# Attention probabilities split into fp16 halves before their transposition, which moves from TensorE to the DMA

**Profiler page.** How to read it: one execution, slowest core, us unless ns; L and a number is a source line. 1 busy time by engine, 2 the same in 40 slices (tenths; PEclk the granted TensorE clock), 3 DMA queues, 4 the chain that set the end, 5 groups by cost and what they waited for, 6 DMA issues and landing times.

```text
span 265.1 us, 6012 instructions
## 1 busy us (share of the span) xinstructions
PE 251.0 (95%) x1798; PEld 152.6 (58%) x1798; DVE 221.4 (84%) x552; ACT 179.9 (68%) x354; POOL 105.1 (40%) x140
## 2 busy tenths in 40 slices
PE   7779999989999999999999999999999999999992
PEld 2736344556556665565666666656567565665662
DVE  1799999878888888888887888977598999788785
ACT  2469799767877777778776777676656565665651
POOL 3550022235333534353343427247673970313311
PEclk9799999999999999999999999999999999999999
DMA  6960000100000000000000000000000000100001
GB/s 226 438 280 2 1 1 0 58 16 24 26 24 8 15 24 24 12 12 24 24 19 9 24 28 23 7 20 24 0 4 0 2 0 0 42 0 0 0 0 40
DMA packets 7040, 9.82 MB, mean 37 GB/s; under 512 B 638, under 2 KB 6359, under 8 KB 6897
## 3 DMA queue, kind: packets, MB, share of 16 engines
q1 hardware_dynamic: 6826, 9.53, 10.4%
q10 hardware_dynamic: 199, 0.09, 0.1%
HBM read 6.26 MB, written 0.52 MB: 26 GB/s over the span
## 4 chain that ended last, share of the span: by engine, by line
PE 65%; DVE 18%; ACT 7%; issue 4%; DMA 2%; DVEq 1%; POOL 0%; SPq 0%; ACTq 0%
PE ps_t L978 13%; PE ps_s L871 8%; PE ps_s L873 8%; PE ps_s L872 8%; PE ps_o L871 6%; PE ps_o L873 6%; PE ps_o L872 6%; DVE xm L812 5%; ACT g_hi L518 4%; DVE v_lo L789 4%; DVE z L570 2%; PE ps_t L871 2%; PE ps_t L873 2%; PE ps_t L872 2%; DMA x_tok<-in_x 1%
## 5 line engine op out<-in xcount | busy, mean ns | idle before, releaser
L304 POOL TENSOR_SCALAR w_att<-w_att,recip 128x589 f32<-128x589 f32 x64 | 54.3, 848 | 103.8 <-DVE recip L655 103.8
L458 ACT ACTIVATE pt_hi<-ps_t 128x512 f16<-128x512 f32 (+1 forms) x80 | 47.1, 590 | 32.0 <-PE ps_t L978 31.3
L452 ACT ACTIVATE w_att<-w_att,shift 128x589 f32<-128x589 f32 (+1 forms) x64 | 49.9, 780 | 4.8 <-DVE w_att L649 4.7
L649 DVE TENSOR_SCALAR_CACHE_REDUCE w_att<-ps_s 128x589 f32<-128x589 f32 (+1 forms) x64 | 49.0, 766 | 4.9 <-PE ps_s L873 3.9
L662 DVE TENSOR_TENSOR pt_lo<-ps_t,pt_hi 128x512 f16<-128x512 f32 x64 | 43.7, 684 | 8.6 <-ACT pt_hi L458 8.6
L978 PE MATMUL ps_t<-ident,w_att 128*128 128x128 f32 (+1 forms) x320 | 48.9, 278 | 0.8 <-issue 0.6
L978 PEld LDWEIGHTS ps_t<-ident,w_att 128*128 128x128 f32 (+1 forms) x320 | 36.9, 143 | 9.6 <-issue 1.1
L871 PE MATMUL ps_s<-kv_hi,g_hi 128*128 (+2 forms) x128 | 37.0, 290 | 0.0
L872 PE MATMUL ps_s<-kv_lo,g_hi 128*128 (+2 forms) x128 | 36.9, 289 | 0.0
L513 ACT ACTIVATE v_hi<-ps_s 128x512 f32<-128x512 f32 x36 | 21.5, 597 | 20.4 <-PE ps_s L873 20.2
L873 PE MATMUL ps_s<-kv_hi,g_lo 128*128 (+2 forms) x128 | 31.1, 289 | 0.0
(11 more groups left out here) (168 smaller groups left out, 472.7 us busy)
## 6 DMA issues: line engine op xcount, KB each, us to landing
w_f<-in_w_ffn SPq DMA_DIRECT2D x1, 3456.0 KB, 15.3
pt_lo<-pt_hi SPq DMA_DIRECT2D x16, 77.0 KB
pt_hi<-ctx_lo SPq DMA_DIRECT2D x16, 51.0 KB
x_tok<-in_x SPq DMA_DIRECT2D x2, 256.0 KB, 5.1
w_att<-in_wk_t SPq DMA_DIRECT2D x1, 512.0 KB, 4.9
w_att<-in_wq_t SPq DMA_DIRECT2D x1, 512.0 KB, 6.0
w_att<-in_wv_t SPq DMA_DIRECT2D x1, 512.0 KB, 7.1
wo<-in_L_xattn_Wo SPq DMA_DIRECT2D x1, 512.0 KB, 7.6
```

Of the source, the lines that this page charges most:

```text
L304: pool.tensor_scalar(e, e, recip[:, p * QT + t:p * QT + t + 1], S_P, ALU.mult, ALU.mult).then_inc(probs_ready, 1)
L452: act.activation(e, e, ACT.Exp, scale=-1.0, bias=shift[:, c], accum_out=denom[:, c]).then_inc(exp_done, 1)
L458: act.activation(pt_hi[0:n, k, :], ps_t[(p * KT + s) % 2][0:n, :], ACT.Copy).then_inc(pt_hi_done, 1)
L649: dve.tensor_scalar(w_att[:, bass.ds((p * QT + t) * KEYS, KEYS)], ps_s[bank][:, 0:KEYS], -EXP_SCALE, None, ALU.mult, ALU.min, accum_out=sh ...
```

**Starting point.**

| | before |
|---|---|
| time, median of 3 runs | 266.81 us (266.58 to 267.58) |
| span of the profiled execution | 265.1 us |
| PE (TensorE) busy | 251.0 us, 95% |
| DVE (VectorE) busy | 221.4 us, 84% |
| ACT (ScalarE) busy | 179.9 us, 68% |
| POOL (GpSimd) busy | 105.1 us, 40% |
| 65 to 157 us, most of attention | PE 91.39, DVE 78.38, ACT 68.18, POOL 36.48 of 92.00 us; granted clock 1.00 |
| row maximum in that stretch, mean | 767 ns, and 82 ns for reading its accumulator |
| DMA queue q1 | 9.53 MB, 10.4% of 16 engines' span |

**Task.**

```python
def layer(x, ctx):                                   # 8 heads of 128, keys = 512 latents + 77 context rows
    ln = layernorm(layernorm(x)); xn = layernorm(ctx)
    q = ln @ Wq + bq
    k, v = split(concat([xn, ln]) @ Wkv + bkv)
    p = softmax(q @ k.T / sqrt(128))                 # for each of 2 batches x 8 heads: 512 x 589
    x = x + tanh(g_xattn) * ((p @ v) @ Wo + bo)
    h = layernorm(x)
    w = top2(softmax(h @ gate_w.T))                  # weights of 8 experts
    y = swiglu(h, shared) + sum(w[:, e] * swiglu(h, expert[e]) for e in range(8))
    return x + tanh(g_ffn) * y
```

**Patch.** The probabilities are no longer normalised in fp32 and transposed by TensorE. S_P times the reciprocal of the row sum is kept in `scaled`; GpSimd (query tiles 0 and 2) and ScalarE (1 and 3) write the fp16 high half of the scaled probabilities, VectorE the low half, both into `halves`, padded to 640 keys. For each query tile one `dma_start_transpose` of 128 x 1280 fp16 (320 KB) on the sync engine's queue brings both halves into `pt`, which has two buffers. The context tile is weighed with three matmuls on 77 rows, where it took two on packed rows, and the packing DMAs are gone. Scores and exponentials run two units ahead instead of one. The expert weights are loaded and split in 8 chunks of 864 columns, one in each of the first 8 units, through two buffers that are refilled on the same queue; before, one load brought them all, and 10 chunks of 704 columns were split in the first 10 units. The helper steps of batch 0 after its attention move two units earlier.

```diff
-PEELED = 6
+PEELED = 8
 PAIRS = (UNITS - PEELED) // 2
 WARM_UP = 13
 HELPED = 5
-W_CHUNK = -(-W_ALL // (PAIRS * P)) * P
-W_PAD = PAIRS * W_CHUNK
+W_PART = W_ALL // (2 * PAIRS)
...
-        pt_hi, pt_lo = sb("pt_hi", [P, KT, SEQ], F16), sb("pt_lo", [P, KT, SEQ], F16)
-        ctx_lo = sb("ctx_lo", [CTX, SEQ], F16)
-        w_f = sb("w_f", [P, W_PAD])
-        w_hi, w_lo = sb("w_hi", [P, W_PAD], F16), sb("w_lo", [P, W_PAD], F16)
+        scaled = sb("scaled", [P, 2 * QT])
+        halves = sb("halves", [P, QT, 2, PADDED], F16)
+        pt = sb("pt", [P, 2, 2 * KT, SEQ], F16)
+        w_f = sb("w_f", [P, 2, W_PART])
+        w_hi, w_lo = sb("w_hi", [P, W_ALL], F16), sb("w_lo", [P, W_ALL], F16)
...
-            with sp.Fori(0, UNITS) as u:
-                sp.wait_ge(pt_hi_done, u * KT + 1)
-                sp.dma_start(pt_lo[0:CTX, QT, :], pt_hi[0:CTX, QT, :]).then_inc(ctx_packed, 16)
-                sp.wait_ge(pt_lo_done, u * KT + 1)
-                sp.dma_start(pt_hi[CTX:, QT, :], ctx_lo[0:ROOM, :]).then_inc(ctx_packed, 16)
-                sp.dma_start(pt_lo[CTX:CTX + REST, QT, :], ctx_lo[ROOM:, :]).then_inc(ctx_packed, 16)
+            def weights(j, c):
+                sp.dma_start(w_f[:, c, :], d["w_ffn"][:, bass.ds(j * (2 * W_PART) + c * W_PART, W_PART)]).then_inc(ld_ffn[c], 16)
+            for c in range(2):
+                weights(0, c)
+            def transposed(u, p, first=False):
+                for t in range(QT):
+                    sp.wait_ge(lo_done, u * QT + t + 1)
+                    if not first:
+                        sp.wait_ge(landed[t], u * 16)
+                    if t == 0 and not (isinstance(u, int) and u < 2):
+                        sp.wait_ge(weighed, u - 1)
+                    sp.dma_start_transpose(pt[:, p, :, t * P:(t + 1) * P],
+                                           halves[:, t, :, :].rearrange("q a k -> q (a k)")).then_inc(landed[t], 16)
+            transposed(0, 0, first=True)
+            def refill(j, c):
+                sp.wait_ge(w_lo_done, j * 2 + c + 1)
+                weights(j + 1, c)
+            for u in range(1, UNITS):
+                transposed(u, u % 2)
+                if u < 2 * PAIRS - 1:
+                    refill((u - 1) // 2, (u - 1) % 2)
...
-                e = probs[:, p, t, :]
-                if u is None:
-                    pool.wait_ge(recip_ready, pool.snap(due, min_val=1, max_val=UNITS * QT))
-                    pool.reg_add(due, due, 1)
-                else:
-                    pool.wait_ge(recip_ready, u * QT + t + 1)
-                pool.tensor_scalar(e, e, recip[:, p * QT + t:p * QT + t + 1], S_P, ALU.mult,
-                                   ALU.mult).then_inc(probs_ready, 1)
-            def normalise_head(u, p):
-                for t in range(QT):
-                    normalise(t, p, u)
+            def high(u, t, p):
+                pool.wait_ge(scaled_ready, u * 2 + t // 2 + 1)
+                if not isinstance(u, int) or u > 0:
+                    pool.wait_ge(landed[t], u * 16)
+                pool.tensor_scalar(halves[:, t, 0, 0:KEYS], probs[:, p, t, :], scaled[:, p * QT + t:p * QT + t + 1], 1.0,
+                                   ALU.mult, ALU.mult).then_inc(hi_pool, 1)
...
-            def probs_high(u, s, p):
-                act.wait_ge(pt_ready, u * KT + s + 1)
-                k = ORDER[s]
-                n = CTX if k == QT else P
-                act.activation(pt_hi[0:n, k, :], ps_t[(p * KT + s) % 2][0:n, :], ACT.Copy).then_inc(pt_hi_done, 1)
+            def high(u, t, p):
+                act.wait_ge(scaled_ready, u * 2 + t // 2 + 1)
+                if not isinstance(u, int) or u > 0:
+                    act.wait_ge(landed[t], u * 16)
+                act.activation(halves[:, t, 0, 0:KEYS], probs[:, p, t, :], ACT.Copy,
+                               scale=scaled[:, p * QT + t:p * QT + t + 1]).then_inc(hi_act, 1)
...
-            def row_recip(u, t, p):
-                c = bass.ds(p * QT + t, 1)
-                dve.wait_ge(exp_done, u * QT + t + 1)
-                dve.reciprocal(recip[:, c], denom[:, c]).then_inc(recip_ready, 1)
-            def probs_low(u, s, p):
-                k = ORDER[s]
-                n = CTX if k == QT else P
-                dst = ctx_lo[:, :] if k == QT else pt_lo[:, k, :]
-                dve.wait_ge(pt_hi_done, u * KT + s + 1)
-                dve.tensor_tensor(dst, ps_t[(p * KT + s) % 2][0:n, :], pt_hi[0:n, k, :],
-                                  ALU.subtract).then_inc(pt_lo_done, 1)
+            def row_recip(u, half, p):
+                c = slice(p * QT + half * 2, p * QT + half * 2 + 2)
+                dve.wait_ge(exp_done, u * QT + half * 2 + 2)
+                dve.reciprocal(recip[:, c], denom[:, c]).then_inc(recip_done, 1)
+                dve.wait_ge(recip_done, u * 2 + half + 1)
+                dve.tensor_scalar(scaled[:, c], recip[:, c], S_P, None, ALU.mult).then_inc(scaled_ready, 1)
+            def low(u, t, p):
+                dve.wait_ge(hi_act if t % 2 else hi_pool, u * 2 + t // 2 + 1)
+                dve.scalar_tensor_tensor(halves[:, t, 1, 0:KEYS], probs[:, p, t, :], scaled[:, p * QT + t:p * QT + t + 1],
+                                         halves[:, t, 0, 0:KEYS], ALU.mult, ALU.subtract).then_inc(lo_done, 1)
...
-            def turn(u, p, between):
+            def turn(u, p, between, ahead=True):
                 q = 1 - p
-                row_maximum(u + 1, 0, q, 0)
-                for k in range(KT):
-                    probs_low(u, k, p)
-                    if k < QT - 1:
-                        row_maximum(u + 1, k + 1, q, (k + 1) % 2)
-                    if k < QT:
-                        row_recip(u + 1, k, q)
-                    between(k)
+                def maximum(t):
+                    if ahead:
+                        row_maximum(u + 2, t, p, t % 2)
+                row_recip(u + 1, 0, q)
+                maximum(0)
+                low(u + 1, 0, q)
+                between(0)
+                maximum(1)
+                low(u + 1, 1, q)
+                between(1)
+                row_recip(u + 1, 1, q)
+                low(u + 1, 2, q)
+                maximum(2)
+                between(2)
+                low(u + 1, 3, q)
+                maximum(3)
+                between(3)
...
-            def transposes(u, s, p, free=False):
-                k = ORDER[s]
-                n = CTX if k == QT else P
-                if free:
-                    pe.wait_ge(pt_lo_done, u * KT + s - 1)
-                for t in range(QT):
-                    if s == 0:
-                        pe.wait_ge(probs_ready, u * QT + t + 1)
-                    last = pe.transpose(ps_t[(p * KT + s) % 2][0:n, t * P:(t + 1) * P],
-                                        probs[:, p, t, k * P:k * P + n], ident[:, :])
-                last.then_inc(pt_ready, 1)
-            def weigh(u, s):
-                k = ORDER[s]
+            def weigh(u, k, p):
                 at, to = u * P + seq_of(u, HEADS) * (KT * INNER - INNER) + k * INNER, seq_of(u, HEADS) * SEQ
                 if not isinstance(u, int):
 
                     at, to = (pe.snap(a, min_val=0, max_val=top) for a, top in ((at, V_COLS - P), (to, SEQ)))
+                if k == 0:
+                    for t in range(QT):
+                        pe.wait_ge(landed[t], u * 16 + 16)
+                n = CTX if k == QT else P
                 v, dst = bass.ds(at, P), ps_o[:, bass.ds(to, SEQ)]
-                if k == QT:
-                    pe.wait_ge(ctx_packed, 16 * (2 * BATCH + 3) + u * (16 * 3))
-                    pe.matmul(dst, v_hi[:, v], pt_hi[:, k, :], start=False, stop=False)
-                    return pe.matmul(dst, v_lo[0:CTX + REST, v], pt_lo[0:CTX + REST, k, :], start=False, stop=False)
-                pe.wait_ge(pt_lo_done, u * KT + s + 1)
-                return split_product(dst, (v_hi[:, v], v_lo[:, v]), (pt_hi[:, k, :], pt_lo[:, k, :]),
+                return split_product(dst, (v_hi[0:n, v], v_lo[0:n, v]), (pt[0:n, p, k, :], pt[0:n, p, KT + k, :]),
                                      start=False, stop=False)
 
-            def turn(u, p, first=False, last=False, between=None):
-                transposes(u, 1, p, not first)
-                scores(u + 1, 1, 1, True)
-                if not first:
-                    weigh(u - 1, 4)
-                scores(u + 1, 2, 0, True)
-                transposes(u, 2, p, True)
-                weigh(u, 1)
-                if between:
-                    between(1)
-                scores(u + 1, 3, 1, True)
-                if between:
-                    between(2)
-                transposes(u, 3, p)
-                weigh(u, 2)
-                transposes(u, 4, p)
-                weigh(u, 0)
-                if not last:
-                    scores(u + 2, 0, 0, True)
-                weigh(u, 3)
-                if between:
-                    between(3)
-                transposes(u + 1, 0, 1 - p)
```

(149 more changed lines are left out.)

3 lines of the change are left out of this document (removed).

**Outcome.** Slower: a run takes 5.2% more time than it did.

The kernel takes 280.57 us (median of 4 runs, 279.95 to 283.0) against 266.81 us: a ratio of 1.0515, 95% interval 1.045 to 1.0579. It is slower by some 14 us, where 257 us had been forecast; the time lies inside the range of 247 to 292 us, on the other side of the kernel before.

What follows compares the result with a forecast made beforehand. The prediction took TensorE as the bound before and VectorE after, with a landing loop of 7.7 us: eight units at 8.3 us save 5, eight at 7.7 save 10, the deeper start costs 5, giving 257 us, range 247 to 292.

Steps and rivals of the forecast that it cites:

- TensorE would shed about 2 us a unit: Attention: TensorE loses 20 fp32 transposes a unit, 2.2 us, gains one product, about 0.2 us, and then needs about 6.9 us.
- A unit took 8.94 us before: Middle of attention before the change: one unit, 93.02 to 101.96, takes 8.94 us with TensorE busy all through.
- VectorE would need 8.1 us: VectorE's work in each of eight attention units after the change: 3.4 maxima, four low halves at 0.75, 0.6 reciprocals, 1.1 weight chunk.
- VectorE would be full at that: Attention: VectorE becomes the bound once TensorE needs about 6.9 us; eight units counted at 8.3 us save 5 us.
- The landing loop: Each attention unit: last DMA's latency, 4 us, plus some 3.7 us besides it, a loop of 7.7 us.
- the list that the forecast gives: Steps in the landing loop besides the DMA: two scores, four products, a maximum and a low half, some 3.7 us.
- Units without a weight chunk: The other eight attention units: VectorE needs 7.0 us, the landing loop sets 7.7 us, saving 10 us.
- The deeper start: Start of attention: unit 0 is split and landed before anything is weighed, which costs 5 us.
- The way to the other side that was named: Transposing DMA of 256-byte rows, 1.3 MB a unit: at 10 us a unit the queue sets the pace, about 285 us.

**Why the forecast of 257 us was wrong.**

The main cause of the 14 us: moving the transposes off TensorE put two serial waits into each unit of attention, either of which alone holds a unit at 8.4 to 8.5 us, where VectorE's work is 7.45 us (before the change a unit took 8.74 us, as the mean of the seven units in the middle that are compared). One is the landing of the last transposed query tile; the other is VectorE's wait for a high half that GpSimd can only write after VectorE's own reciprocal. With both taken away the kernel took 254.4 us, 12 us faster than before the change; with only the landing wait taken away 271.4 us; with only the reciprocal moved early 276.7 us. Neither alone brings the kernel back to 267 us. Held like this, a unit gains only 0.2 us, and that pays for nothing of what the waits cost besides: the start and the drain of attention took 8.5 us more (1.1 us with both waits away), and TensorE's clock fell in some of the waits, which made a unit 9.20 us on average in these seven.

- TensorE would shed about 2 us a unit and cease to be the limit. Right: in seven units its busy time fell from 60.64 us to 50.78 us, part of that at the lower clock, and to 46.51 us at the full clock with both waits away, 2.0 us a unit less than before. VectorE's busy time stayed at 52 us in those units (52.2 before, 52.6 after), so at most 9 of 61.2 us could be gained there, and only if VectorE never waited.
- A unit took 8.94 us before. Too long by 0.2 us: this was one unit, and units alternate between about 8.56 and 8.95 us. Over sixteen units the forecast counted some 3 us as saved that were never spent.
- VectorE would need 8.1 us in a unit with a weight chunk. Too much by 0.65 us: with no waits left the unit took 7.45 us. Low halves start 0.75 us apart, as sized; what follows a row maximum starts 0.70 us behind it, not 0.85 us, since the 0.08 us for reading the accumulator overlap with it, and that is 0.6 us for four.
- VectorE would be full at that. This step failed. The order of its instructions was read for its work and not for its dependences: reciprocal, scaling, GpSimd's 0.76 us high half and the low half follow one another with nothing between, and VectorE stands still for 0.89 us a unit, 1.1 us with the smaller wait ahead of the first low half. With the second reciprocal moved ahead of the first low half that wait was gone. By luck the two errors cancel in part: the forecast used 8.3 us (0.2 us above its own 8.1 us, without a reason), and 8.53 us were measured at the full clock.
- The landing loop would be 7.7 us, with 4 us from issue to landing and 3.7 us for the rest. This step failed too. The 4 us were right (4.0 us for the last query tile of a unit, 3.5 us in the median of all). The 3.7 us are right only for two products, a score tile, a maximum and a low half (3.8 us measured); the list that the forecast gives, with twice the products and score tiles, comes to about 5.8 us (estimate: 4.3 us on TensorE, 0.7 and 0.8 us on VectorE, from the same trace), so the number was met by luck. The time that a transposing DMA holds its issuing queue, 1.4 to 1.5 us each, was left out. With the reciprocal early the chain that bound took two units: 4.3 us on TensorE, 5.2 us on VectorE, 3.2 us of issues and 4.0 us of landing, 8.3 us a unit.
- TensorE's idleness had no price. At the full clock the larger of the two limits did set the unit (8.53 us), but at 50.78 of 64.39 us busy, TensorE's granted clock averaged 0.92 in seven units, and three of the seven units took about 10 us instead of 8.53 us. Eight matmuls of zeros ahead of the landing wait of each unit brought the clock to 1.00 there and the kernel from 280.6 to 276.0 us. The Trainium skill, TensorE: Matmul & The Clock Gate, section "HAM oscillation — how this bites in real kernels", describes a kernel whose array is throttled again in its waits for a DMA, so that every tile starts at the lower clock. This trace agrees for some waits and not for every one: behind one of 2.26 us the matmuls stood 0.43 us apart, behind one of 2.34 us 0.22 us apart.
- Units without a weight chunk would take 7.7 us. They took 8.95 us (53.7 us for six), and 7.8 us with both waits away. One of them has a wait of another kind, GpSimd's layer-norm factors ahead of its high half, 3.19 us on VectorE; it stayed when the other two were gone (2.91 us).
- The deeper start would cost 5 us. Start and drain cost 8.5 us (5.2 and 3.3 us); with the two waits away they cost 1.1 us together. Of the start, 2.9 us went with the landing wait alone.
- The way to the other side that was named, a DMA too slow for 1.3 MB a unit, did not occur. The DMA engines' mean busy share was 0.93 in the seven units, but leaving six weight chunks out changed nothing (280.4 us), and with both waits away they kept a pace of 7.45 us. The Trainium skill, Advanced Engine Details and Errata, section "X-Bar Transpose (TRN2)", expects 350 to 400 GB/s per core for transposing DMAs. The most seen here in a stretch of attention is 228 GB/s, weight chunks included, at a busy share of 1.11; whether that was the ceiling no run here shows.

What stays open: a variant in which the weighing lags one unit further, with a third buffer for the transposed halves, was not tried, so that the 254 us can be approached with the true data is only argued. How much of the two single gains (9.1 and 3.9 us) comes with the edits and how much with the preparation, which varied by 2 us between runs without a change in its code, is open too; the 26.2 us are clear of that.

**What to carry to other kernels.**

When work is moved from a full engine to a DMA, price the new round trip through all engines, issue time on the queue included, and walk the next engine's instruction order for every dependence that leaves it and comes back: equal limits in parallel hide each other, and an experiment that removes only one of them shows a fraction of what both are worth. Put the producer of a cross-engine dependence several long instructions ahead of its consumer: with nothing between, VectorE waited 0.89 us here, with one row maximum between still 0.2 us. TensorE, once it waits, can lose its clock on top; a few matmuls of zeros in the wait tell that part apart.

**What was not expected of the hardware.**

A transposing DMA of 320 KB, in packets of 256 bytes, from and to the core's own memory, lands 3.5 us after its issue (median of 64), as long as a plain load of 432 KB took, and holds its issuing queue for 1.36 us (median), where the small plain copies before held it for 0.70 to 0.79 us. TensorE's waits of 2.3 us did not always bring the clock down: after 2.26 us the matmuls ran at 1.2 GHz, after 2.34 us two units later at 2.4 GHz.
